# Depthwise convolution of layer 1: the last four strips made with taps on ScalarE, GpSimd and VectorE, like the first four

## The chip, the cores and the metric

The kernel runs on the eight cores of one Trainium2 chip. Each core takes one image of the batch of eight and works alone; no data goes between cores. The time of a run is that of the slowest core, in microseconds. A core has five engines with instruction streams of their own, which wait for each other by semaphores: TensorE (matmuls, into the PSUM banks), VectorE, ScalarE (activation functions, scaled copies), GpSimd, and SyncE, which issues the DMAs here.

## The reference

Two layers follow each other on an image of 64 x 64 pixels and 192 channels. Layer 0 is a projection, a depthwise 3 x 3 convolution, a state-space scan in two directions, a gate and an MLP. Layer 1 sends 96 channels through three dense convolutions and the other 96 through a norm, a projection, a depthwise 3 x 3 convolution with SiLU, and a selective scan in four directions:

```python
xr_n = _ln(xr, ln_g, ln_b)
xz = jnp.einsum('bhwc,ec->bhwe', xr_n, in_proj_w)
xi, z = (xz[..., :D_INNER], xz[..., D_INNER:])          # D_INNER = 192
xi = jax.nn.silu(_conv(xi, conv2d_w, conv2d_b, groups=D_INNER))
...
x_dbl = jnp.einsum('bkdl,kcd->bkcl', xs4, x_proj_w)     # four directions of xi
...
delta = jax.nn.softplus(jnp.einsum('bkrl,kdr->bkdl', dts, dt_proj_w) + dt_proj_b[None, :, :, None])
...
h = jnp.exp(d_t[..., None] * A) * h + (d_t * u_t)[..., None] * b_t[:, :, None, :]
```

The change concerns `_conv(..., groups=D_INNER)`: each of the 192 channels is convolved with nine weights of its own.

## The kernel before

**The order.** `order()` writes one list of steps, (name, index, part), for the whole kernel. Each engine goes through this list and issues what it has to do in each step, so the list sets every engine's program order; engines meet only by semaphores. Letters stand for stages: `c` is layer 0's gate and MLP, `e` the norm, in-projection and depthwise convolution of layer 1, `f` the projection to step sizes, B and C and the scan's inputs, `s` the scan, `d` the dense convolutions (woven into the scan), `g` and `h` the end.

**Strips and half strips.** The image is cut into eight strips of eight rows (512 pixels). The 192 channels are two halves `j` of 96 partitions. A half strip is 96 x 512. `e.ln(i)` makes the norm of strip i, `e.inproj(i)` projects it in four parts (two are written to the padded image `YE`, in the tensor SC; two are the gate, with a SiLU), and `e.conv(i)` has nine parts: 0 and 4 begin half 0 and half 1, parts 1 to 3 and 5 to 7 are VectorE's, part 8 is the SiLU and the DMA to `xcd`.

**Two ways to make a half strip.** `EARLY` is 4. For strips 0 to 3, ScalarE makes taps 7 and 8 (`side_taps`: one scaled copy with the bias into the output tile, one into `O8`), GpSimd adds the two (`side`, line 1800), and VectorE adds taps 0 to 6, one `scalar_tensor_tensor` each (line 1505), where each waits for the one before. The output tiles are four small buffers in XI and BRS. For strips 4 to 7, TensorE makes taps 0 to 4 with five matmuls against diagonal matrices `DG1` (in BRS, built by ten GpSimd instructions in `e.begin`) into one of two PSUM banks kept for it; VectorE makes tap 5 with a `tensor_scalar` (line 1698), taps 6 to 8 with line 1505, and adds the bank (a `tensor_tensor`, line 1502). The outputs are written to `C1`, in the tensor RB, where stage `f` reads them; their SiLU is done for two strips at once, and SyncE writes each pair to `xcd`.

**The order around the change.** The late strips are interleaved by hand with the first steps of stage `f`, whose long steps are ScalarE's (Relu, Abs, Exp, Ln) and GpSimd's (`f.soft` 2 and 3: one softplus add of 96 x 1024 each, line 1886). In `e.conv(i)` part 8, ScalarE waits for both halves of strip i, for every i; for i = 5 and 7 it then does the SiLU of the pair and preloads the Exp and Ln table. `f.drive` 0 and 2 are VectorE's products, 1 and 3 its subtractions. The list from strip 4 on reads (c and the two image copies are over):

```text
conv4.0 f.project0.0 inproj6.0 ln7.0 f.project0.1 conv4.1 f.steps0.0 inproj6.1 ln7.1 f.steps0.1 conv4.2
inproj6.2 f.steps0.2 ln7.2 conv4.3 f.steps0.3 inproj6.3 f.soft0.0 ln7.3 conv4.4 f.soft0.1 ln7.4 conv4.5
f.soft0.2 conv4.6 conv4.7 f.soft0.3 conv4.8 f.steps1.0 conv5.0 inproj7.0 f.steps1.1 conv5.1 inproj7.1
f.steps1.2 conv5.2 inproj7.2 f.steps1.3 conv5.3 f.drive0.0 inproj7.3 conv5.4 f.drive0.1 conv5.5 conv5.6
f.drive0.2 conv5.7 conv5.8 f.drive0.3 conv6.0 f.soft1.0 conv6.1 conv6.2 f.soft1.1 conv6.3 conv6.4
f.soft1.2 conv6.5 conv6.6 f.soft1.3 conv6.7 f.rest0.0 conv6.8 conv7.0 f.rest0.1 conv7.1 conv7.2
f.rest0.2 conv7.3 conv7.4 f.rest0.3 conv7.5 f.rest0.4 conv7.6 conv7.7 f.rest0.5 conv7.8 s0.0 ...
```

**The scan.** Its buffers (SC, BRS, PTS) lie where stage `e` has its tiles, so at `s0` SyncE waits for the end of `e` (the last SiLU among it) and then issues the scan's first reads: BRS (B and C rows), PTS (inputs), SC (step sizes). Then VectorE does a multiplication and a scan instruction for each of 328 units, and GpSimd a multiplication.

**Banks.** `Flow.take_banks` gives each matmul step a PSUM bank. From the late strips on, stage `f` has banks 0 to 2, the `e` steps that are left take two banks in turn, and `e.conv` has the other two.

Helpers record most operations, so in the profile a line is often that of a helper: 678 is every matmul, 1075 every activation, 1502 every `tensor_tensor` and 1505 every `scalar_tensor_tensor` of VectorE, 1929 every DMA of SyncE.

Of the kernel before, what the change touches and what calls it, by code (L numbers as in the profile page):

```python
# [42 lines left out]
NTAP = 6  # L43
PE_TAPS = 3

EARLY, LATE_TAPS = 4, 5


def e_taps(i):

    return 0 if i < EARLY else LATE_TAPS


def e_steps_before(m):

    return 24 * (NTAP - PE_TAPS) + sum(6 if q < 2 * EARLY else 9 - LATE_TAPS for q in range(m))

# [177 lines left out]
def emptied(name, i, p):  # L235
# [36 lines left out]
    if name == "e.inproj":  # L272
        return [("e_rows", 2 * i + p + 1) if p < 2 else ("e_zact", 2 * i + p - 1)]
    if name == "e.conv" and p in (0, 4) and e_taps(i):
        return [("half", 2 * i + p // 4 + 1)]
    if name == "f.project" and i % 2 == 0 and p < 2:
# [12 lines left out]
def released(name, i, p):  # L289
# [18 lines left out]
    "rim": {"a": 1, "d": 1, "e": 1},  # L308
    "diag": {"a": 3 * PE_TAPS, "e": 2 * LATE_TAPS},
    "taps": {"a": 24, "e": 2 * EARLY}, "side": {"a": 24, "e": 2 * EARLY}, "conv": {"a": 24, "e": 2 * (8 - EARLY)},  # L310
    "half": {"a": 24, "e": 16}, "silu": {"a": 8, "e": e_silus(7)},
# [44 lines left out]
class Flow:  # L356
# [13 lines left out]
    def take_banks(self, steps):  # L370
# [3 lines left out]
        free_from = [0] * NP  # L374
        for n, step in enumerate(steps):
            for j, (name, m) in enumerate(emptied(*step)):

                tail = tail or step[0] == "e.conv"
                if step[0] == "e.conv":
                    bank = NP + 2 + step[2] // 4  # L380
                elif tail and step[0][0] == "e":
                    bank = turn = NP + (turn - NP + 1) % 2
                elif step[0] == "h.base" and step[1] >= 6:

                    bank = NP + 2 * (step[1] % 2) + step[2] // 2
                elif step[0] == "a.conv":

                    bank = NPRE - 2 + step[1] % 2
                elif step[0][0] == "a":
                    bank = turn = (turn + 1) % (NPRE - 2)  # L390
                elif step[0][0] in "abce":
                    bank = turn = (turn + 1) % NPRE
                else:
                    bank = min(range(NP), key=free_from.__getitem__)
                    assert free_from[bank] <= n
                if bank < NP:
                    free_from[bank] = place[released(*step)]
                self.banks[step, j] = bank, last.get(bank)
                last[bank] = self.at(name, m, step[0][0])
# [37 lines left out]
class Tiles:  # L437


    def __init__(self, nc, A, ctx):  # L440
# [132 lines left out]
        self.wip, self.wig = br(384, 96), br(384, 96)  # L573
        self.DG1 = br(2 * LATE_TAPS * 96, 96).rearrange("p (t c) -> p t c", c=96)
        self.ZO = [br(1024, 96).rearrange("p (j n) -> p j n", j=2),
# [61 lines left out]
def strip(i):  # L637
# [8 lines left out]
    "d": [("d_xl", 8), ("d_c3", 8)],  # L646
    "e": [("silu", e_silus(7)), ("conv", 2 * (8 - EARLY)), ("side", 2 * EARLY), ("e_z", 8), ("e_p", 32)],
    "f": [("f_dt", 64), ("f_xp", 16), ("f_sp", 32), ("f_p1", 32), ("f_x2", 64)],
# [18 lines left out]
def tensor_steps(K, X):  # L667
# [33 lines left out]
    def a_conv(m, tap):  # L701
        i, j = divmod(m, 3)
        if tap == 0:
            if m == 0:
                pe.wait_ge(*X.at("diag", 3 * PE_TAPS, "a"))
                pe.wait_ge(*X.at("rim", 1, "a"))
# [191 lines left out]
    def e_inproj(i, e):  # L898
        if i == 0 and e == 0:
            pe.wait_ge(*X.at("e_wg", 1))  # L900
            pe.wait_ge(*X.at("diag", 2 * LATE_TAPS, "e"))
            pe.wait_ge(*X.at("rim", 1, "e"))
        pe.wait_ge(*X.at("e_xn", i + 1))
        pb = bank(("e.inproj", i, e))
        mm(pb[0:96, :], K.wig[:, e * 96:(e + 1) * 96], K.XN[i % 2], True, True).then_inc(S["e_p"], 1)

    def e_conv(i, p):
        if e_taps(i) and p in (0, 4):
            j = p // 4
            pe.wait_ge(*X.at("e_rows", 2 * min(i + 1, 7) + 2))  # L910
            pb = bank(("e.conv", i, p))
            for tap in range(e_taps(i)):
                t = mm(pb[0:96, :], K.DG1[:, j * LATE_TAPS + tap, :], tap_rows(K.YE[:, j], i, tap), tap == 0, tap == e_taps(i) - 1)
            t.then_inc(S["conv"], 1)

# [123 lines left out]
    def h_final(i, p):  # L1039
# [8 lines left out]
        if p % 2:  # L1048
# [4 lines left out]
          "c.mlp": c_mlp, "c.mlp2": c_mlp2, "d.conv1": d_conv1, "d.conv2": d_conv2, "d.conv3": d_conv3,  # L1053
          "e.begin": e_begin, "e.ln": e_ln, "e.inproj": e_inproj, "e.conv": e_conv,
          "f.project": f_project, "f.steps": f_steps, "f.rest": f_rest, "s": s_slot, "g.mean": g_mean, "g.var": g_var,
# [15 lines left out]
def scalar_steps(K, X):  # L1071
# [207 lines left out]
    def e_conv(i, p):  # L1279
        if p in (0, 4):  # L1280
            j = p // 4
            if i >= EARLY:
                return
            if i >= 2:
                ac.wait_ge(*X.at("xco", 32 * (i - 1)))
# [212 lines left out]
def vector_steps(K, X):  # L1498
# [14 lines left out]
    def merge_taps(m, x, pb, img, w, i):  # L1513
# [7 lines left out]
        v.wait_ge(*X.at("tap", m + 1))  # L1521
        v.wait_ge(*X.at("conv", m + 1, "a"))
        tt(x, x, pb[:, :], ADD).then_inc(S["half"], 1)
# [5 lines left out]
    def a_conv(m, tap):  # L1529
        i, j = divmod(m, 3)  # L1530
        if tap == 0:
            if m == 0:
                v.wait_ge(*X.at("diag", 3 * PE_TAPS, "a"))
                v.wait_ge(*X.at("rim", 1, "a"))
# [147 lines left out]
    def e_conv(i, p):  # L1682
# [3 lines left out]
        m, w, done = 2 * i + j, W1 + 9 * j, e_steps_before(2 * i + j)  # L1686
        x, taps = K.convolved(i, j), range(e_taps(i), 9 if e_taps(i) else 7)
        if q == 1:
            v.wait_ge(*X.at("rim", 1, "e"))
            v.wait_ge(*X.at("e_rows", 2 * min(i + 1, 7) + 2))  # L1690
            if i < EARLY:
                v.wait_ge(*X.at("side", m + 1, "e"))
        for tap in taps[(q - 1) * len(taps) // 3:q * len(taps) // 3]:
            if tap > taps[0]:
                v.wait_ge(S["more"], done + tap - taps[0])
            weight = K.V[0:96, w + tap:w + tap + 1]
            if i >= EARLY and tap == taps[0]:
                t = v.tensor_scalar(rows8(x), tap_rows(K.YE[:, j], i, tap), weight, K.vec("cdb", j), MUL, ADD)
            else:
                t = stt(rows8(x), tap_rows(K.YE[:, j], i, tap), weight, rows8(x), MUL, ADD)  # L1700
            t.then_inc(S["more" if tap < 6 or e_taps(i) else "half"], 1)
        if q == 3 and e_taps(i):
            v.wait_ge(S["more"], done + len(taps))
            v.wait_ge(*X.at("conv", m - 2 * EARLY + 1, "e"))
            tt(x, x, X.bank(("e.conv", i, 4 * j))[0:96, :], ADD).then_inc(S["half"], 1)

# [82 lines left out]
def gpsimd_steps(K, X):  # L1789
# [76 lines left out]
    def e_begin(_, p):  # L1866
        if p == 0:
            po.memset(K.dtw, 0.0).then_inc(S["f_wd"], 1)
        if p:
            for j, tap in itertools.product(range(2), range(LATE_TAPS)):  # L1870
                weight = K.V[0:96, W1 + 9 * j + tap:W1 + 9 * j + tap + 1]
                po.tensor_scalar(K.DG1[:, j * LATE_TAPS + tap, :], K.IDENT[0:96, 0:96], weight, 1.0,
                                 MUL, MUL).then_inc(S["diag"], 1)

    def e_conv(i, p):
        if p in (0, 4) and i < EARLY:
            side("e", 2 * i + p // 4, K.convolved(i, p // 4), K.O8[p // 4][0:96])
# [513 lines left out]
```

## Time and profile before

| what | value |
|---|---|
| median of 3 runs (lowest, highest) | 2609.06 us (2578.84, 2627.89) |
| the profiled execution | 2596.68 us |
| its span, slowest core (core 4) | 2594.7 us |
| spans of the eight cores | 2532.7 to 2594.7 us |
| busy on core 4: TensorE, VectorE, ScalarE, GpSimd | 75%, 71%, 48%, 55% |
| DMA | 319.94 MB, 123 GB/s in the mean |

The profile is of one execution, on the slowest core. Times of single instructions are read from timelines: an instruction's start, its length, and in brackets how long its engine had stood idle and what ended that. TensorE is called PE, VectorE DVE, ScalarE ACT, GpSimd POOL, SyncE SP. An fp32 matmul has two records.

### The profile page before, as it was taken

To read this page: it belongs to the slowest core of one execution; us is meant where nothing else is said; L and a number is where in the kernel's file an instruction comes from. 1 tells how busy PE (TensorE), PEld (TensorE's weight loads), DVE (VectorE), ACT (ScalarE), POOL (GpSimd) and SP (SyncE) were. 2 spreads that over 40 slices of the span, in tenths; PEclk is the share of its full clock that TensorE was granted. 3 is DMA by queue.
4 is the path that set the end of the run, shared out by engine and by line. 5 is a ranking of instruction groups with operands and counts; after the bars stand their busy time and mean duration, and the time that the engine had idled before them with its cause. 6 is when DMAs were issued, how large, how long until landed. Compare 5 with 4: busy or idle time off the path is not lost. (4 is left out here: it accounts for less than half of the span.)

```text
span 2594.7 us, 29468 instructions; the slowest of 8 cores (2532.7 to 2594.7 us)
## 1 busy us (share of the span) xinstructions
PE 1950.0 (75%) x9586; PEld 876.0 (34%) x9586; DVE 1834.9 (71%) x1539; ACT 1249.4 (48%) x2215; POOL 1417.6 (55%) x739
## 2 busy tenths in 40 slices
PE   7993989877899979567666665565678878756768
PEld 3552777763333323122111111111222222213315
DVE  3572444443222436599999999999999998998993
ACT  3552434331234456676665655654555554553542
POOL 1122555442101001367676777768898887877771
PEclk9885888787789989788887777676899898887775
DMA  3334222224213112646555555466645667567352
GB/s 87 117 115 70 89 95 86 86 83 154 91 49 107 33 43 86 187 131 177 139 151 156 141 152 148 122 178 159 154 129 144 151 161 176 137 162 178 93 141 71
DMA packets 174829, 319.94 MB, mean 123 GB/s; under 512 B 34220, under 2 KB 91800, under 8 KB 174680
## 3 DMA queue, kind: packets, MB, share of 16 engines
q1 hardware_dynamic: 174680, 318.07, 45.9%
q8 instruction: 79, 1.29, 0.2%
q14 instruction: 70, 0.57, 0.1%
HBM read 226.31 MB, written 91.68 MB: 123 GB/s over the span
## 5 line engine op out<-in xcount | busy, mean ns | idle before, releaser
L1894 POOL TENSOR_TENSOR SC<-SC,BRS 128x1024 f32<-128x1024 f32 x384 | 955.3, 2495 | 336.1 <-DVE SC L1750 240.4
L1750 DVE TENSOR_TENSOR_SCAN SC<-SC,CR,PU 128x1024 f32<-128x1024 f32 x244 | 572.6, 2347 | 46.5 <-ACT SC L1075 14.0
L678 PE MATMUL PU<-PTS,SELB 128*128 128x512 bf16 x656 | 244.5, 462 | 462.5 <-DVE SC L1750 442.9
L1075 ACT ACTIVATE SC<-SC,A 128x1024 f32<-128x1024 f32 x328 | 374.0, 1141 | 124.6 <-DMA SC<-dld 122.4
L1502 DVE TENSOR_TENSOR PU<-PU,BRS 128x1024 f32<-128x1024 f32 x328 | 397.1, 1211 | 24.0 <-PE PU L678 23.6
L678 PE MATMUL PY<-SC,CB 128*32 128x256 f32 x3072 | 292.6, 463 | 0.1
L678 PEld LDWEIGHTS PU<-PTS,SELB 128*128 128x128 bf16 x656 | 50.9, 102 | 679.5 <-issue 673.3
L678 PE MATMUL PU<-RA,RB 128*128 128x64 f32 (+3 forms) x774 | 248.4, 477 | 27.2 <-DVE RA L1502 26.5
L1750 DVE TENSOR_TENSOR_SCAN SC<-SC,PU 128x1024 f32<-128x1024 f32 x84 | 192.1, 2287 | 24.0 <-ACT SC L1075 13.3
L1839 POOL TENSOR_TENSOR RB<-RA,RB 128x768 f32<-128x768 f32 x64 | 116.2, 1816 | 161.2 <-issue 113.2
L678 PEld LDWEIGHTS PU<-RA,RB 128*128 128x128 f32 (+2 forms) x774 | 134.1, 222 | 124.6 <-issue 95.7
L678 PE MATMUL PB<-RA,PX 96*128 96x512 f32 x288 | 169.1, 677 | 0.6 <-ACT SC L1075 0.6
L678 PEld LDWEIGHTS PY<-SC,CB 128*32 128x32 f32 x3072 | 71.5, 120 | 227.6 <-issue 182.8
L1900 POOL TENSOR_TENSOR SC<-SC,BRS 128x1024 f32<-128x1024 f32 x56 | 132.0, 2357 | 11.6 <-ACT SC L1075 11.2
L1861 POOL TENSOR_TENSOR RA<-RA 128x1536 f32<-128x1536 f32 x8 | 27.4, 3420 | 201.3 <-DMA RA<-y0d 201.3
L1075 ACT ACTIVATE RA<-PB 32x128 f32<-32x128 f32 (+4 forms) x197 | 86.2, 438 | 87.6 <-PE PB L678 40.4
L1505 DVE SCALAR_TENSOR_TENSOR T<-RA,V,T 128x512 f32<-128x512 f32 x96 | 80.9, 843 | 64.2 <-POOL T L1800 61.6
L678 PE MATMUL PB<-RA,RB 128*128 128x64 f32 (+2 forms) x478 | 119.7, 403 | 1.9 <-issue 1.9
L1075 ACT ACTIVATE SC<-PB 128x512 f32<-128x512 f32 x112 | 61.8, 595 | 104.9 <-PE PB L678 80.9
L1075 ACT ACTIVATE RA<-PU 128x384 f32<-128x384 f32 (+2 forms) x194 | 74.7, 385 | 70.1 <-DVE PU L1502 46.3
L1800 POOL TENSOR_TENSOR T<-T,PX 128x512 f32<-128x512 f32 x24 | 31.7, 1321 | 137.7 <-ACT PX L1075 137.6
L1075 ACT ACTIVATE PU<-SC,A 128x1024 f32<-128x1024 f32 x56 | 62.5, 1116 | 88.9 <-DVE SC L1750 88.9
(285 smaller groups left out, 3275.3 us busy)
## 6 DMA issues: line engine op xcount, KB each, us to landing
SC<-dld SPq DMA_DIRECT2D x192, 512.0 KB
BRS<-bcd SPq DMA_DIRECT2D x64, 512.0 KB, 8.5
PTS<-ptd SPq DMA_DIRECT2D x288, 64.0 KB, 4.2
ptd<-RA SPq DMA_DIRECT2D x22, 576.0 KB, 4.0
y0d<-RA SPq DMA_DIRECT2D x64, 192.0 KB, 6.8
RA<-y0d SPq DMA_DIRECT2D x16, 768.0 KB, 6.3
yd<-YS SPq DMA_DIRECT2D x96, 128.0 KB, 3.8
tkd<-RB SPq DMA_DIRECT2D x32, 262.0 KB, 2.6
```

The lines of the kernel that those rows point to most:

```text
L678: return nc.tensor.matmul(out, w, x, start=start, stop=stop, skip_group_check=True)
L1075: return ac.activation(out, in_, f, **kw)
L1502: return v.tensor_tensor(out, a, b, op)
L1505: return v.scalar_tensor_tensor(out, a, s, b, op0, op1)
L1750: v.tensor_tensor_scan(h, a, x, 0.0 if first else K.CR[:, gi:gi + 1], MUL, ADD).then_inc(S["s_scan"], 1)
L1800: po.tensor_tensor(o, o, o8, ADD).then_inc(S["side"], 1)
L1839: po.tensor_tensor(K.MM[u % 2].rearrange("p (h t) -> p h t", h=6), K.EE[u % 2].rearrange("p (h t) -> p h t", h=6), K.GS[u % 2].unsqueeze(1 ...
L1861: po.tensor_tensor(K.Y0, K.Y0, K.Y1, ADD).then_inc(S["c_ysum"], 1)
L1894: po.tensor_tensor(K.HC[:, w % NHC, :], K.H[:, w % NH, :], K.BR[:, (w // 24) % NBR, 1, w % 2, :], MUL).then_inc(S["s_mulC"], 1)
L1900: po.tensor_tensor(K.H[:, w % NH, :], K.H[:, w % NH, :], K.BR[:, (w // 24) % NBR, 0, w % 2, :], MUL).then_inc(S["po_mul"], 1)
```

## The change

`LATE_TAPS` and `e_taps` go; all eight strips are made in the way of the first four. TensorE's `e_conv`, GpSimd's diagonals and the waits for them go; ScalarE's `side_taps` and GpSimd's `side` run for every half strip; VectorE makes seven taps for each. The places in the list stay: ScalarE's two taps and GpSimd's sum are issued in parts 0 and 4, where TensorE's matmuls were. The outputs of strips 4 to 7 still go to `C1`, their SiLU is still made in pairs, and the DMAs are the same. The 960 columns of `DG1` stay allocated. From strip 4 on, the remaining `e` steps take four banks in turn instead of two. Besides this the counts of the semaphores follow.

```diff
@@ -43,17 +43,12 @@
 NTAP = 6
 PE_TAPS = 3
 
-EARLY, LATE_TAPS = 4, 5
-
-
-def e_taps(i):
-
-    return 0 if i < EARLY else LATE_TAPS
+EARLY = 4
 
 
 def e_steps_before(m):
 
-    return 24 * (NTAP - PE_TAPS) + sum(6 if q < 2 * EARLY else 9 - LATE_TAPS for q in range(m))
+    return 24 * (NTAP - PE_TAPS) + 6 * m
 
 
 def e_silus(i):
@@ -271,8 +266,6 @@
         return [("vr", i + 1)]
     if name == "e.inproj":
         return [("e_rows", 2 * i + p + 1) if p < 2 else ("e_zact", 2 * i + p - 1)]
-    if name == "e.conv" and p in (0, 4) and e_taps(i):
-        return [("half", 2 * i + p // 4 + 1)]
     if name == "f.project" and i % 2 == 0 and p < 2:
         return [("f_xd", i + p + 1)]
     if name == "f.steps" and p < 4:
@@ -306,8 +299,7 @@
     **{f"tok{j}": {"a": 256, "h": 64} for j in range(2)},
     "weights": {"a": 32, "b": 16, "d": 48, "e": 16, "f": 48},
     "rim": {"a": 1, "d": 1, "e": 1},
-    "diag": {"a": 3 * PE_TAPS, "e": 2 * LATE_TAPS},
-    "taps": {"a": 24, "e": 2 * EARLY}, "side": {"a": 24, "e": 2 * EARLY}, "conv": {"a": 24, "e": 2 * (8 - EARLY)},
+        "taps": {"a": 24, "e": 16}, "side": {"a": 24, "e": 16},
     "half": {"a": 24, "e": 16}, "silu": {"a": 8, "e": e_silus(7)},
     "mean": {"g": 8, "e": 8}, "xm": {"g": 16, "e": 8}, "sq": {"g": 16, "e": 8},
     "var": {"g": 8, "e": 8}, "vr": {"g": 8, "e": 8}, "rstd": {"g": 8, "e": 8},
@@ -373,13 +365,11 @@
         place = {step: n for n, step in enumerate(steps)}
         free_from = [0] * NP
         for n, step in enumerate(steps):
+            tail = tail or step == ("e.conv", EARLY, 0)
             for j, (name, m) in enumerate(emptied(*step)):
 
-                tail = tail or step[0] == "e.conv"
-                if step[0] == "e.conv":
-                    bank = NP + 2 + step[2] // 4
-                elif tail and step[0][0] == "e":
-                    bank = turn = NP + (turn - NP + 1) % 2
+                if tail and step[0][0] == "e":
+                    bank = turn = NP + (turn - NP + 1) % 4
                 elif step[0] == "h.base" and step[1] >= 6:
 
                     bank = NP + 2 * (step[1] % 2) + step[2] // 2
@@ -571,7 +561,7 @@
         self.SQ1, self.RS1 = sc(512, 96), sc(512, 96)
         self.O8 = [sc(512) for _ in range(2)]
         self.wip, self.wig = br(384, 96), br(384, 96)
-        self.DG1 = br(2 * LATE_TAPS * 96, 96).rearrange("p (t c) -> p t c", c=96)
+        br(960)
         self.ZO = [br(1024, 96).rearrange("p (j n) -> p j n", j=2),
                    self.PTS[0:96, 0:1024].rearrange("p (j n) -> p j n", j=2)]
         self.CV = [XI[0:96, :, :, :].rearrange("p i a c -> p (i a c)")[:, strip(i)] for i in range(3)] + [br(512, 96)]
@@ -644,7 +634,7 @@
     "b": [("b_ysum", 64), ("b_y", 64), ("b_state", 64), ("b_dx", 64), ("b_cb", 64), ("b_exp", 128)],
     "c": [("c_x1", 16), ("c_mlp", 16), ("c_hs", 8), ("c_ysum", 8)],
     "d": [("d_xl", 8), ("d_c3", 8)],
-    "e": [("silu", e_silus(7)), ("conv", 2 * (8 - EARLY)), ("side", 2 * EARLY), ("e_z", 8), ("e_p", 32)],
+    "e": [("silu", e_silus(7)), ("side", 16), ("e_z", 8), ("e_p", 32)],
     "f": [("f_dt", 64), ("f_xp", 16), ("f_sp", 32), ("f_p1", 32), ("f_x2", 64)],
     "h": [("h_copy", 16), ("h_mm", 16), ("h_gate", 16)],
 }
@@ -702,7 +692,7 @@
         i, j = divmod(m, 3)
         if tap == 0:
             if m == 0:
-                pe.wait_ge(*X.at("diag", 3 * PE_TAPS, "a"))
+                pe.wait_ge(*X.at("diag", 3 * PE_TAPS))
                 pe.wait_ge(*X.at("rim", 1, "a"))
             pe.wait_ge(*X.at("a_rows", 3 * min(i + 1, 7) + 3))
             bank(("a.conv", m, 0))
@@ -898,20 +888,10 @@
     def e_inproj(i, e):
         if i == 0 and e == 0:
             pe.wait_ge(*X.at("e_wg", 1))
-            pe.wait_ge(*X.at("diag", 2 * LATE_TAPS, "e"))
             pe.wait_ge(*X.at("rim", 1, "e"))
         pe.wait_ge(*X.at("e_xn", i + 1))
         pb = bank(("e.inproj", i, e))
         mm(pb[0:96, :], K.wig[:, e * 96:(e + 1) * 96], K.XN[i % 2], True, True).then_inc(S["e_p"], 1)
-
-    def e_conv(i, p):
-        if e_taps(i) and p in (0, 4):
-            j = p // 4
-            pe.wait_ge(*X.at("e_rows", 2 * min(i + 1, 7) + 2))
-            pb = bank(("e.conv", i, p))
-            for tap in range(e_taps(i)):
-                t = mm(pb[0:96, :], K.DG1[:, j * LATE_TAPS + tap, :], tap_rows(K.YE[:, j], i, tap), tap == 0, tap == e_taps(i) - 1)
-            t.then_inc(S["conv"], 1)
 
     def f_project(p, part):
         kk, v = p // 8, p % 8
@@ -1051,7 +1031,7 @@
     do = {"a.turn": a_turn, "a.project": a_project, "a.conv": a_conv, "a.tokens": a_tokens, "b.setup": b_setup,
           "b.prepare": b_prepare, "b.mix": b_mix, "b.out": b_out, "c.gate": c_gate, "c.outp": c_outp,
           "c.mlp": c_mlp, "c.mlp2": c_mlp2, "d.conv1": d_conv1, "d.conv2": d_conv2, "d.conv3": d_conv3,
-          "e.begin": e_begin, "e.ln": e_ln, "e.inproj": e_inproj, "e.conv": e_conv,
+          "e.begin": e_begin, "e.ln": e_ln, "e.inproj": e_inproj,
           "f.project": f_project, "f.steps": f_steps, "f.rest": f_rest, "s": s_slot, "g.mean": g_mean, "g.var": g_var,
           "h.base": h_base, "h.final": h_final}
     return do
@@ -1279,9 +1259,7 @@
     def e_conv(i, p):
         if p in (0, 4):
             j = p // 4
-            if i >= EARLY:
-                return
-            if i >= 2:
+            if 2 <= i < EARLY:
                 ac.wait_ge(*X.at("xco", 32 * (i - 1)))
             ac.wait_ge(*X.at("e_rows", 2 * min(i + 1, 7) + 2))
             side_taps("e", 2 * i + j, 96, K.convolved(i, j), K.O8[j][0:96], 2, K.YE[:, j], W1 + 9 * j, K.vec("cdb", j), i)
@@ -1519,7 +1497,7 @@
             v.wait_ge(S["more"], n * m + q + 1)
         stt(rows8(x), tap_rows(img, i, 6), K.V[:, w + 6:w + 7], rows8(x), MUL, ADD).then_inc(S["tap"], 1)
         v.wait_ge(*X.at("tap", m + 1))
-        v.wait_ge(*X.at("conv", m + 1, "a"))
+        v.wait_ge(*X.at("conv", m + 1))
         tt(x, x, pb[:, :], ADD).then_inc(S["half"], 1)
 
     def a_begin(_, p):
@@ -1530,7 +1508,7 @@
         i, j = divmod(m, 3)
         if tap == 0:
             if m == 0:
-                v.wait_ge(*X.at("diag", 3 * PE_TAPS, "a"))
+                v.wait_ge(*X.at("diag", 3 * PE_TAPS))
                 v.wait_ge(*X.at("rim", 1, "a"))
             v.wait_ge(*X.at("a_rows", 3 * min(i + 1, 7) + 3))
         if tap == NTAP:
@@ -1684,25 +1662,17 @@
         if p == 8 or q == 0:
             return
         m, w, done = 2 * i + j, W1 + 9 * j, e_steps_before(2 * i + j)
-        x, taps = K.convolved(i, j), range(e_taps(i), 9 if e_taps(i) else 7)
+        x = K.convolved(i, j)
         if q == 1:
             v.wait_ge(*X.at("rim", 1, "e"))
             v.wait_ge(*X.at("e_rows", 2 * min(i + 1, 7) + 2))
-            if i < EARLY:
-                v.wait_ge(*X.at("side", m + 1, "e"))
-        for tap in taps[(q - 1) * len(taps) // 3:q * len(taps) // 3]:
-            if tap > taps[0]:
-                v.wait_ge(S["more"], done + tap - taps[0])
+            v.wait_ge(*X.at("side", m + 1, "e"))
+        for tap in range((q - 1) * 7 // 3, q * 7 // 3):
+            if tap:
+                v.wait_ge(S["more"], done + tap)
             weight = K.V[0:96, w + tap:w + tap + 1]
-            if i >= EARLY and tap == taps[0]:
-                t = v.tensor_scalar(rows8(x), tap_rows(K.YE[:, j], i, tap), weight, K.vec("cdb", j), MUL, ADD)
-            else:
-                t = stt(rows8(x), tap_rows(K.YE[:, j], i, tap), weight, rows8(x), MUL, ADD)
-            t.then_inc(S["more" if tap < 6 or e_taps(i) else "half"], 1)
-        if q == 3 and e_taps(i):
-            v.wait_ge(S["more"], done + len(taps))
-            v.wait_ge(*X.at("conv", m - 2 * EARLY + 1, "e"))
-            tt(x, x, X.bank(("e.conv", i, 4 * j))[0:96, :], ADD).then_inc(S["half"], 1)
+            stt(rows8(x), tap_rows(K.YE[:, j], i, tap), weight, rows8(x), MUL, ADD).then_inc(
+                S["more" if tap < 6 else "half"], 1)
 
     def f_begin(_, p):
         X.take_over(v, "c")
@@ -1866,14 +1836,9 @@
     def e_begin(_, p):
         if p == 0:
             po.memset(K.dtw, 0.0).then_inc(S["f_wd"], 1)
-        if p:
-            for j, tap in itertools.product(range(2), range(LATE_TAPS)):
-                weight = K.V[0:96, W1 + 9 * j + tap:W1 + 9 * j + tap + 1]
-                po.tensor_scalar(K.DG1[:, j * LATE_TAPS + tap, :], K.IDENT[0:96, 0:96], weight, 1.0,
-                                 MUL, MUL).then_inc(S["diag"], 1)
 
     def e_conv(i, p):
-        if p in (0, 4) and i < EARLY:
+        if p in (0, 4):
             side("e", 2 * i + p // 4, K.convolved(i, p // 4), K.O8[p // 4][0:96])
 
     def f_begin(_, p):
```

## Rows read from the trace of the kernel before

**Rows 1.** Spans and mean granted TensorE clock of two of the cores.

```profile
core 0: 2532.7 us, clock 0.834
...
core 4: 2594.7 us, clock 0.806
```

**Rows 2.** Page, busy time: us, share of the span, instructions.

```profile
PE 1950.0 (75%) x9586; PEld 876.0 (34%) x9586; DVE 1834.9 (71%) x1539; ACT 1249.4 (48%) x2215; POOL 1417.6 (55%) x739
```

**Rows 3.** Timeline of VectorE: start, length, operation, count, idle before it.

```profile
910.12 5.45 DVE L1505 SCALAR_TENSOR_TENSOR BRS<-SC,V,BRS 96x512 f32<-96x512 f32 x7 [3.91 <-POOL BRS L1800]
...
979.73 0.54 DVE L1698 TENSOR_SCALAR RB<-SC,V 96x512 f32<-96x512 f32 x1
...
1000.54 0.69 DVE L1502 TENSOR_TENSOR SC<-SC 96x512 f32<-96x512 f32 x1 [16.73 <-ACT SC L1075]
...
1001.72 4.29 DVE L1505 SCALAR_TENSOR_TENSOR RB<-SC,V,RB 96x512 f32<-96x512 f32 x3
1006.04 0.68 DVE L1502 TENSOR_TENSOR RB<-RB,PU 96x512 f32<-96x512 f32 x1
1006.65 1.85 DVE L1698 TENSOR_SCALAR RB<-SC,V 96x512 f32<-96x512 f32 x1
...
1011.48 1.22 DVE L1502 TENSOR_TENSOR RA<-T,RB 96x1024 f32<-96x1024 f32 x1
...
1036.96 0.68 DVE L1502 TENSOR_TENSOR RB<-RB,PU 96x512 f32<-96x512 f32 x1 [0.64 <-PE PU L678]
```

**Rows 4.** Timeline of ScalarE, early strips to the last SiLU.

```profile
907.24 0.80 ACT L1075 ACTIVATE BRS<-SC,V 96x512 f32<-96x512 f32 x1
...
908.55 0.67 ACT L1075 ACTIVATE RA<-PU,V 128x512 f32<-128x512 f32 x1
...
983.89 0.60 ACT L1075 ACTIVATE XI<-PB 128x512 f32<-128x512 f32 x1 [2.90 <-DMA xcd<-BRS]
...
1000.41 1.04 ACT L1075 ACTIVATE PX<-PX 96x1024 f32<-96x1024 f32 x1
...
1006.76 0.68 ACT L1075 ACTIVATE B<-PB,V 96x512 f32<-96x512 f32 x1 [3.23 <-DVE RB L1502]
...
1013.79 1.28 ACT L1075 ACT_TABLE_LOAD   x1
1015.08 1.06 ACT L1075 ACTIVATE PTS<-PTS 96x1024 f32<-96x1024 f32 x1
1018.53 1.91 ACT L1075 ACTIVATE RB<-RB 96x2048 f32<-96x2048 f32 x1 [2.39 <-DVE RB L1502]
...
1040.96 1.91 ACT L1075 ACTIVATE RB<-RB 96x2048 f32<-96x2048 f32 x1
```

**Rows 5.** Busy us by stretch: length; PE, PEld, DVE, ACT, POOL; PEclk, DMA.

```profile
1000.50:1043.80 43.30, 36.05 (x82) 13.33 (x80) 39.01 (x43) 29.91 (x35) 10.84 (x4) 0.92 0.31 93
...
1060.00:1200.00 140.00, 96.42 (x378) 31.66 (x377) 126.16 (x73) 100.61 (x158) 92.38 (x36) 0.84 0.58 158
```

**Rows 6.** Timeline of SyncE's queue after the last SiLU.

```profile
1043.98 3.66 SPq L1929 DMA_DIRECT2D BRS<-bcd  x4
```

**Rows 7.** Timeline of TensorE: one half strip's matmuls, and the scan's first.

```profile
971.55 4.46 PE L678 MATMUL PU<-SC,BRS 96*96 96x512 f32 x10
...
1057.96 1.86 PE L678 MATMUL PU<-PTS,SELB 128*128 128x512 bf16 x4 [18.94 <-DMA PTS<-ptd]
```

**Rows 8.** Timeline of GpSimd: a convolution add and two softplus adds.

```profile
908.73 1.26 POOL L1800 TENSOR_TENSOR BRS<-BRS,SC 96x512 f32<-96x512 f32 x1 [20.91 <-ACT SC L1075]
...
1002.66 2.80 POOL L1886 TENSOR_TENSOR T<-T,XT 96x1024 f32<-96x1024 f32 x1 [28.43 <-ACT XT L1075]
1005.42 2.79 POOL L1886 TENSOR_TENSOR T<-T,PX 96x1024 f32<-96x1024 f32 x1
```

**Rows 9.** Groups by line and shape, 950 to 1300: undisturbed softplus adds.

```profile
L1886 POOL TENSOR_TENSOR T<-T,RA 96x1024 f32<-96x1024 f32 x2 | 4.7, 2348 | 0.0
```

**Rows 10.** Core 0, VectorE on RB: lengths min/median/max, first and last start.

```profile
L1698 DVE TENSOR_SCALAR RB<-SC,V x8: 536/536/1862, 921.5 to 975.2; 96x512 f32<-96x512 f32 x8
```

## Prediction

> **What bounds the kernel now.** I read the spans of the cores first, then the page's busy times, then busy times by stretch, and last the engines' timelines from the second layer's convolution to the first scan step.
>
> The slowest of eight cores counts. Core 4 is the slowest, at 2594.7 us, and core 0 is 62 us shorter at a higher granted clock [rows 1]. Over the span TensorE has the largest busy share, 75%, but that is a mean over stages [rows 2]. The stage that the change touches lies between 979.7 us (VectorE's first instruction for strip 4, [rows 3]) and 1042.87 us, where ScalarE's last SiLU of 1.91 us ends [rows 4]. In its busy part, 1000.5 to 1043.8, VectorE works 39.0 of 43.3 us and TensorE 36.1, at a granted clock of 0.92 of the full 2.4 GHz [rows 5]. What matters is who waits: VectorE waits 16.73 us for ScalarE before 1000.54 and hardly at all from there until its last sum, which ends at 1037.64 after a wait for TensorE of 0.64 us [rows 3]. So from 1000.5 VectorE sets the pace, although TensorE is nearly as busy.
>
> The end of this stage carries on. SyncE reads the scan's B and C rows from 1043.98 on, after the last SiLU, since the scan takes the convolution's memory [rows 6]; TensorE waits 18.94 us for its first load, until 1057.96 [rows 7]. After that VectorE is busy 126 of 140 us [rows 5], so nothing downstream takes a delay back. The last SiLU's delay is the kernel's delay.
>
> **What is removed.** Forty matmuls with diagonals, five for each of eight half strips, in two records each: the ten records of one half strip take 4.46 us [rows 7], so all take 35.7 us of TensorE. Their diagonals (ten small GpSimd instructions, made early in the MLP stage) go as well. I count both at nothing: TensorE held VectorE up by 0.64 us only, and the diagonals are ready long before anyone reads them. If VectorE were not the cover, the gain would be at most TensorE's 35.7 us, but then VectorE's own added work comes out below it. On VectorE each half strip loses a tensor_scalar, three taps and a sum with PSUM. The in-projections and the last norm get four banks instead of two; nobody waits for those banks in this stretch, so nothing, and at most the 0.64 us.
>
> **What is added.** Per half strip of the last four strips ScalarE now makes two taps, GpSimd adds them and VectorE makes the other seven. The trace has exactly this for the early strips. ScalarE starts at 907.24, is free again at 908.55 (1.31 us), GpSimd's add takes 1.26 us from 908.73, VectorE starts at 910.12 and its seven taps are 5.45 us long [rows 3, 4, 8]. So a hand-off costs 2.88 us from ScalarE's start to VectorE's start, and seven taps about 5.4 us. No new DMA is issued and no queue of SyncE is passed; ScalarE gets 8 x 1.31 = 10.5 us and GpSimd 8 x 1.26 = 10.1 us more.
>
> One more price is in the rows. The three taps from 1001.72 take 4.29 us, although seven take 5.45, so one of them was held for about 2 us (4.29 less 3/7 of 5.45); GpSimd's softplus add runs at 1002.66 just then, and the next tensor_scalar (1006.65) takes 1.85 us, against 0.54 at 979.73, under the second add (1005.42, 2.79 us) [rows 3, 8]. Between them the sum with a PSUM operand at 1006.04 ran through the same add in 0.68 us [rows 3]. The adds themselves took 2.80 and 2.79 us, and 2.35 undisturbed [rows 8, 9]. So a tap with both inputs in SBUF and a GpSimd add run one after the other: an add that falls among taps takes its own length from VectorE, 2.35 us for a softplus add and 1.26 us for a convolution add. After the change no PSUM sum stands among the taps, so I charge every such add in full. The lower end is no charge, the upper the disturbed 2.80.
> The Trainium skill (SBUF — State Buffer, Who interferes with whom) has a rule that speaks against this change: a VectorE instruction with two SBUF inputs contends with a GpSimd instruction that reads SBUF, and the one that comes later blocks until the other is done. The trace agrees: the tap at 1001.72 and the add at 1002.66 ran in turn. By the rule every add among taps is paid in full and the sum is the +30 us below; by the stalls that already stand in the trace alone (1.95 for the held tap and 1.31 for the tensor_scalar, twice, 6.6 us) it would be +25.
>
> **The chain, step by step**, in the trace's time. Strip 4, first half: ScalarE stands idle for 2.90 us before 983.89, waiting for a DMA [rows 4]; the two side taps fit there, from about 980.9. VectorE starts at 983.8 instead of 979.73 and ends, with one norm subtraction between, near 989.8, well before 1000.54. This costs nothing; without that idle time it would push ScalarE's chain to the last norm by 1.31 us.
> Strip 4, second half: ScalarE's slot after the last norm is 1000.41 [rows 4]. VectorE starts at 1000.41 + 2.88 = 1003.3. Both softplus adds of the first pair fall in: 5.4 + 2 x 2.35 = 10.1, end 1013.4.
> Strip 5, first half: on ScalarE a wait for that half strip stands ahead (before, 3.23 us until 1006.76 [rows 4]), then two evictions (1.17, as below), then the side taps. 1013.4 + 1.17 + 2.88 = 1017.4; taps end 1022.8; two products of the first chain at about 1.2 us [rows 3]: 1025.2.
> Strip 5, second half: ScalarE, free at 1015.9, has ten evictions (twelve fill 1006.76 to 1013.79, so 0.58 each: 5.8), a table load and a SiLU of the gate (1013.79 to 1016.14, 2.35) [rows 4]: 1024.0, and + 2.88 = 1026.8, which is later than VectorE's 1025.2. Four taps, a product, three taps: 5.4 + 1.2, end 1033.4.
> Strip 6, first half: the SiLU of strips 4 and 5 and a table load stand ahead on ScalarE (1.91 at 1018.53, and 1.28 for a load as at 1013.79: 3.2) [rows 4], then 2.88: VectorE at 1039.5. Among its taps fall the other convolution add (1.26) and two softplus adds (4.7): end 1050.9. Second half, its add already made: 1056.3.
> Strip 7: ScalarE waits for strip 6, so 2.88 again: 1059.2. First half 5.4 + 1.26: 1065.8. Second half: 1071.2. SiLU of the pair, its table loaded during the wait, 1.91: 1073.1.
> Before it was 1042.87, so **+30.2 us**. VectorE's own share: 1037.64 to 1071.2, of which the longer taps are about 13, the exposed hand-offs about 16 and the adds about 5 more than now; 3.3 us come back, since now a table load and other ScalarE work lie between 1037.64 and 1040.96 [rows 3, 4].
>
> Ends of the unknown costs: with no stall at all the 12 us charged fall away, +18. With adds at 2.80 (+3), the hand-offs of strips 6 and 7, second halves, exposed too (2 x 2.88) and some 3 us of evictions waiting for a slower TensorE, +42.
>
> **Rivals.**
> *Stalls or hand-offs lighter or heavier than charged*: +18 (about 2621) or +42 (about 2645), as above. For the first speaks that TensorE's long idle time frees ScalarE's order a little; against it the 4.29 us row.
> *A colder TensorE makes it worse than 2%.* Without the matmuls TensorE idles more from 980 on. If it came into the scan at the lower level, 1.2 GHz, its 96.4 us at 0.84 in 1060 to 1200 [rows 5] would be 162, more than the stretch holds: +22, together +52. It decides once TensorE's work in a stretch passes VectorE's 126 us. Against it: now too TensorE idles 18.94 us right before the scan [rows 7] and the stretch still has 0.84.
> *Faster: the granted clock pays it back.* Core 0, at 0.834, is 62 us shorter than core 4, at 0.806 [rows 1]. Matmul work falls by 35.7 of 1950 us, 1.8%; if the clock rose by as much, 0.015, that would be 0.015 / 0.028 x 62 = 33 us, about 2600 in all, and it ends on the faster side from 30 us on. Against it: core 0 leads already by 58 us when the strips begin (its first tensor_scalar starts at 921.5 [rows 10], core 4's at 979.7), so the clock earns its time before the matmuls that go, and VectorE paces what follows.
>
> **Numbers.** The sum is made on the profiled execution, 2596.68 us (2 us around its span): 2626.9. The median of the three runs is 2609.06 and they spread from 2579 to 2628. I take the mean of the four times, 2603, plus 30: **2633 us**. Chances: +30 with its neighbourhood 0.60, lighter 0.16, heavier 0.12, beyond 2% by a colder TensorE or a chain that I don't see 0.09, paid back by the clock 0.03. The cases from +18 to +42 give 2621 to 2645; with the spread of single runs, some 20 us either way, 2604 to 2664. About 2% (52 us) is what a measurement of this kernel can tell from no change: faster 0.02, within 0.86, slower 0.12.
>
> **What would show it.** Right: in the changed profile seven taps of about 0.75 us per half strip at line 1505, one tap of 2 to 3 us under each GpSimd add, VectorE idle five times for 1.6 to 5 us until GpSimd's add from strip 4's second half on, the last SiLU near 1073, and the scan's span unchanged. Wrong: taps that don't stretch (then +18), the scan's start moving less than the SiLU, a granted clock in the scan's first 140 us far from 0.84, or a longer wait of VectorE for ScalarE before the last norm (then the side taps did not fit into the idle 2.90 us).

## The result and the profile after

Over 22 runs each, the changed kernel takes 2610.31 us in the median (2592.89 to 2653.93) and the kernel before 2582.61 us (2564.99 to 2627.89). The ratio is **1.0116, 95% interval 1.0095 to 1.0137**: some 30 us slower, within 2%. The medians are over all runs; the ratio leaves out the runs in a slower state that some executions of either show.

To find where it went I measure a stage from the end of strip 3's last tap to the end of the last SiLU. It does not depend on how fast layer 0 was on a core, and that differs by up to 58 us between the cores. In the kernel before, strip 3's last seven taps, on VectorE's timeline of core 4, are:

```profile
974.36 5.45 DVE L1505 SCALAR_TENSOR_TENSOR BRS<-SC,V,BRS 96x512 f32<-96x512 f32 x7 [1.26 <-POOL BRS L1800]
```

They end at 979.81 and the last SiLU ends at 1042.87 [rows 4]: 63.06 us, and 63.0 to 63.2 on all eight cores. The changed kernel's profiled execution has a span of 2602.0 us on core 6. Its VectorE timeline, which answers to [rows 3]:

```profile
944.33 5.45 DVE L1483 SCALAR_TENSOR_TENSOR BRS<-SC,V,BRS 96x512 f32<-96x512 f32 x7 [1.26 <-POOL BRS L1770]
953.83 1.53 DVE L1483 SCALAR_TENSOR_TENSOR RB<-SC,V,RB 96x512 f32<-96x512 f32 x2 [4.06 <-POOL RB L1770]
...
971.14 0.69 DVE L1480 TENSOR_TENSOR SC<-SC 96x512 f32<-96x512 f32 x1 [11.38 <-ACT SC L1055]
973.90 9.38 DVE L1483 SCALAR_TENSOR_TENSOR RB<-SC,V,RB 96x512 f32<-96x512 f32 x7 [2.08 <-POOL RB L1770]
987.36 5.45 DVE L1483 SCALAR_TENSOR_TENSOR RB<-SC,V,RB 96x512 f32<-96x512 f32 x7 [4.08 <-POOL RB L1770]
...
996.79 3.10 DVE L1483 SCALAR_TENSOR_TENSOR RB<-SC,V,RB 96x512 f32<-96x512 f32 x4 [1.60 <-POOL RB L1770]
...
1009.41 15.64 DVE L1483 SCALAR_TENSOR_TENSOR RB<-SC,V,RB 96x512 f32<-96x512 f32 x14 [5.02 <-POOL RB L1770]
1027.99 11.70 DVE L1483 SCALAR_TENSOR_TENSOR RB<-SC,V,RB 96x512 f32<-96x512 f32 x14 [2.93 <-POOL RB L1770]
```

After the last norm (971.14) VectorE waits five times for GpSimd's sum, 15.7 us in all. Of the five blocks of taps behind these waits three are stretched: seven taps alone take 5.45 us, here once 9.38, and fourteen, which would take 10.82 us undisturbed (5.37 from the first of seven to the start of what follows, as from 987.36 to 992.73, and 5.45 for the other seven), take 15.64 and 11.70. ScalarE's timeline shows the other side of the waits, and the end:

```profile
953.68 0.60 ACT L1055 ACTIVATE XI<-PB 128x512 f32<-128x512 f32 x1 [1.41 <-DMA xcd<-BRS]
...
983.32 0.68 ACT L1055 ACTIVATE B<-PB,V 96x512 f32<-96x512 f32 x1 [7.87 <-DVE RB L1483]
...
1025.09 0.81 ACT L1055 ACTIVATE RB<-SC,V 96x512 f32<-96x512 f32 x1 [10.91 <-DVE RB L1483]
...
1039.72 1.91 ACT L1055 ACTIVATE RB<-RB 96x2048 f32<-96x2048 f32 x1 [5.83 <-DVE RB L1483]
```

VectorE's last half strips and ScalarE's first taps for the next take turns in waiting: 7.87 and 10.91 us on one side, 4.08 and 2.93 on the other. The last SiLU ends at 1041.63, so the stage takes 91.85 us; on the eight cores 91.7 to 91.9. **The stage is 28.7 us longer**, and this is the kernel's 30 us within its interval (24.5 to 35.4 us of 2582.6). Busy time by stretch, as in [rows 5] (length; PE, PEld, DVE, ACT, POOL; granted clock; DMA):

```profile
971.10:1041.60 70.50, 20.00 (x26) 6.07 (x26) 53.23 (x56) 37.85 (x48) 20.18 (x11) 0.55 0.19 56
...
1060.10:1200.10 140.00, 93.66 (x361) 31.39 (x365) 122.93 (x70) 99.92 (x157) 91.12 (x35) 0.82 0.57 153
```

TensorE now has 20 us of work in 70, and its granted clock fell to 0.55 in the mean there, near the lower of its two levels, 1.2 GHz. The scan's first 140 us are as before, 0.82 and 123 us of VectorE against 0.84 and 126 [rows 5]. From the last SiLU to the scan's first multiplication it is 17.3 us in the mean of the cores, before 18.2.

### The profile page after: what moved, and what is told of

It reads as the page before. It is cut to its first block and busy times, and to the rows that moved or that the text cites. A ratio compares the mean times of both kernels' runs of the same rounds, so it can differ in the third digit from the quotient of the medians.

```text
span 2602.0 us, 29238 instructions; the slowest of 8 cores (2553.7 to 2602.0 us)
## 1 busy us (share of the span) xinstructions
PE 1859.6 (71%) x9414; PEld 845.1 (32%) x9506; DVE 1853.0 (71%) x1555; ACT 1258.6 (48%) x2231; POOL 1429.4 (55%) x737
## 5 line engine op out<-in xcount | busy, mean ns | idle before, releaser
L668 PE MATMUL PU<-PTS,SELB 128*128 128x512 bf16 x568 | 219.9, 462 | 482.7 <-DVE SC L1720 443.9
L668 PE MATMUL PU<-RA,RB 128*128 128x64 f32 (+3 forms) x774 | 224.7, 442 | 30.1 <-DVE RA L1480 27.4
L668 PEld LDWEIGHTS PU<-RA,RB 128*128 128x128 f32 (+2 forms) x774 | 124.3, 208 | 115.6 <-issue 85.7
L668 PE MATMUL PB<-RA,CB 96*96 96x512 f32 x128 | 86.8, 766 | 34.5 <-ACT RA L1055 21.2
L1720 DVE TENSOR_TENSOR_SCAN SC<-PU,CR,SC 128x1024 f32<-128x1024 f32 x44 | 102.5, 2329 | 4.3 <-ACT PU L1055 1.5
```

Of the source, the lines that this page charges most:

```text
L668: return nc.tensor.matmul(out, w, x, start=start, stop=stop, skip_group_check=True)
L1720: v.tensor_tensor_scan(h, a, x, 0.0 if first else K.CR[:, gi:gi + 1], MUL, ADD).then_inc(S["s_scan"], 1)
```

## The experiments

All are read by the same stage: 63.1 us before, 91.8 after.

**1. The hand-offs.** In the changed kernel, ScalarE's and GpSimd's part of each half strip is moved ahead in the list:

```diff
-    first += merged(mlp[mlp_end:], chain[0])
+    late = merged(mlp[mlp_end:], chain[0])
+    for step, ahead in ((("e.conv", 4, 4), ("f.project", 0, 0)), (("e.conv", 5, 0), ("f.soft", 0, 1)),
+                        (("e.conv", 5, 4), ("e.conv", 4, 8)), (("e.conv", 6, 0), ("e.conv", 5, 5)),
+                        (("e.conv", 6, 4), ("e.conv", 5, 5)), (("e.conv", 7, 0), ("e.conv", 5, 8)),
+                        (("e.conv", 7, 4), ("e.conv", 5, 8))):
+        late.remove(step)
+        late.insert(late.index(ahead), step)
+    first += late
```

> The changed kernel with ScalarE's two taps and GpSimd's sum of every late half strip issued earlier in the list (strip 4's second half right behind its first, strip 5's before the softplus steps and before the wait of conv4.8, strips 6 and 7's before the wait of conv5.8). Stage meant: from the end of strip 3's last tap to the end of the last SiLU, 63.1 us before, 91.8 after. Theory (VectorE paces, and 15.7 us of its idle time are exposed hand-offs): the five idle times of 1.6 to 5 us go, up to four convolution adds of 1.26 us now fall among taps instead, so the stage takes 76 to 82 us and the kernel gains 10 to 15 us on the changed one. Rival (VectorE's longer taps and the port alone make the slowdown, the idle times only mirror ScalarE's own chain): ScalarE's work moves the same waits elsewhere and the stage stays at 88 to 92 us.

The stage takes 79.7 to 80.0 us on the eight cores, and the kernel is at 1.0064 of the kernel before (1.0036 to 1.0091), from 1.0116: some 13 us, within the 10 to 15 expected. VectorE's taps on core 3:

```profile
966.25 0.69 DVE L1488 TENSOR_TENSOR SC<-SC 96x512 f32<-96x512 f32 x1 [10.60 <-ACT SC L1063]
966.86 16.68 DVE L1491 SCALAR_TENSOR_TENSOR RB<-SC,V,RB 96x512 f32<-96x512 f32 x14
...
985.85 3.09 DVE L1491 SCALAR_TENSOR_TENSOR RB<-SC,V,RB 96x512 f32<-96x512 f32 x4
...
989.99 5.09 DVE L1491 SCALAR_TENSOR_TENSOR RB<-SC,V,RB 96x512 f32<-96x512 f32 x3
...
997.22 25.58 DVE L1491 SCALAR_TENSOR_TENSOR RB<-SC,V,RB 96x512 f32<-96x512 f32 x28
```

No block of taps waits for GpSimd after the last norm. The gain is 12.0 of the 15.7 us, because GpSimd's sums now fall among taps: three taps from 989.99 take 5.09 us, where three alone take 2.31. The rival is out: the idle time was the order's, not a chain of ScalarE's.

**2. TensorE before the change.** The kernel before, with one of the five matmuls; taps 1 to 4 of strips 4 to 7 are left out:

```diff
-            for tap in range(e_taps(i)):
-                t = mm(..., tap == 0, tap == e_taps(i) - 1)
+            for tap in range(1):
+                t = mm(..., True, True)
```

> The kernel before with one matmul of five per late half strip; taps 1 to 4 are left out of strips 4 to 7. Theory (VectorE paces the late strips, TensorE's matmuls are covered): stage 62 to 63.2 us against 63.1, the 0.64 us wait for TensorE at the end goes at most. Rival (TensorE at 36 of 43 us is as much the bound): 28 us of matmuls less give a stage of 45 to 55 us.

The stage takes 59.7 to 60.0 us, 3.3 less. Neither number was right: TensorE does not pace the stage (that would be 45 to 55), but its matmuls were not wholly covered either. The end shows where they counted; VectorE and then ScalarE, on core 0:

```profile
1006.39 0.68 DVE L1502 TENSOR_TENSOR RB<-RB,PU 96x512 f32<-96x512 f32 x1
```

```profile
1007.11 1.91 ACT L1075 ACTIVATE RB<-RB 96x2048 f32<-96x2048 f32 x1 [0.98 <-DVE RB L1502]
```

The last SiLU follows VectorE's last sum at once. Before, it began 3.3 us after that sum (1037.64 to 1040.96, [rows 3, 4]), since ScalarE was still at evictions of stage `f`, whose matmuls stood behind those with the diagonals (the last ten records of these run from 1032.40 to 1036.85, the matmul for the first eviction below from 1036.69), and loaded its table after them. ScalarE of the kernel before, core 4:

```profile
1037.97 0.59 ACT L1075 ACTIVATE RA<-PB 96x512 bf16<-96x512 f32 x1 [2.89 <-PE PB L678]
1039.06 0.59 ACT L1075 ACTIVATE RA<-PB 96x512 bf16<-96x512 f32 x1 [0.49 <-PE PB L678]
1039.67 1.28 ACT L1075 ACT_TABLE_LOAD   x1
```

Behind the last norm the stage became 3.9 us shorter: these 3.3 us, and the 0.64 that VectorE had waited for TensorE. Ahead of it, it became 0.6 us longer: with fewer matmuls the last norm came 21.4 us after strip 3 in the mean of the cores, against 20.8.

**3. The softplus adds, after.** The changed kernel with GpSimd's first four softplus adds made over 8 of 1024 columns; the rest of those sums is left out:

```diff
-            po.tensor_tensor(K.R0[u % NR], K.R0[u % NR], K.LG[u % NL], ADD)...
+            n = 8 if u < 4 else 1024
+            po.tensor_tensor(K.R0[u % NR][:, 0:n], K.R0[u % NR][:, 0:n], K.LG[u % NL][:, 0:n], ADD)...
```

> The changed kernel with GpSimd's first four softplus adds cut from 1024 to 8 columns; the rest of those four sums is left out. Theory (taps and adds shut each other out): the seven taps that took 9.38 us take 5.5, the fourteen that took 15.64 take about 12 (the convolution add is still among them), the stage falls from 91.8 to about 84. Rival (taps were slowed by something else): 91 to 92.

The stage takes 83.8 to 84.0 us. VectorE on core 6:

```profile
961.32 5.45 DVE L1483 SCALAR_TENSOR_TENSOR RB<-SC,V,RB 96x512 f32<-96x512 f32 x7 [2.08 <-POOL RB L1770]
...
992.90 11.70 DVE L1483 SCALAR_TENSOR_TENSOR RB<-SC,V,RB 96x512 f32<-96x512 f32 x14 [5.02 <-POOL RB L1770]
```

9.38 us became 5.45 and 15.64 became 11.70: 3.93 us for each pair of adds, so **1.97 us for each softplus add among taps**. What is left in 11.70, over 10.82, is 0.88 us for the one convolution add in it; one tap takes 1.64 us there, against 0.75.

**4. TensorE after the change.** The changed kernel with the forty matmuls kept, into the banks that they had; nothing reads them. Against the kernel before, ScalarE, GpSimd and VectorE are changed and TensorE isn't:

```diff
 def e_conv(i, p):
-            if i >= EARLY:
-                return
-            if i >= 2:
+            if 2 <= i < EARLY:
...
-        x, taps = K.convolved(i, j), range(e_taps(i), 9 if e_taps(i) else 7)
+        x, taps = K.convolved(i, j), range(7)
```

> The changed kernel with TensorE still making the forty matmuls against the diagonals, into the banks they had; nothing reads them. Theory (TensorE is off the path, its idle time costs only about 0.6 us in evictions that wait for slower matmuls ahead of the last norm): stage 91 to 92.5 us, the last norm 20.8 us after strip 3 instead of 21.3. Rival (a colder TensorE is a good part of the slowdown): stage 88 or less.

The stage takes 90.6 to 91.8 us: five cores are at 91.6 to 91.8, and three at 90.6 to 90.7, where the last norm came 18.9 us after strip 3 instead of 20.6 to 20.8. In the rest the norm came 0.6 us earlier than after the change, as expected. The three were earlier because of TensorE's granted clock in the 18.8 us after strip 3. Here it is on cores 0 and 1 (length; PE, PEld, DVE, ACT, POOL; granted clock; DMA):

```profile
929.60:948.40 18.80, 15.59 (x37) 5.97 (x36) 5.75 (x8) 17.08 (x26) 1.26 (x1) 1.00 0.34 98
...
940.50:959.30 18.80, 15.41 (x33) 5.89 (x32) 5.75 (x8) 15.65 (x23) 1.26 (x1) 0.91 0.34 98
```

It was 1.00 on the three cores, where the matmuls in that stretch, two records each, took 1.02 to 1.12 us instead of up to 1.92 and ScalarE's evictions waited less for them; 0.91 on the other five, as on all eight cores before the change; and 0.74 to 0.75 after the change. TensorE had stood idle for 3.2 to 3.4 us just before on all eight, so what kept the clock up on three of them stays open. From the last norm to the last SiLU the granted clock was 0.76 to 0.81 here, against 0.55 after the change. So a busier TensorE gives back at most 1.2 us of 28.7, all of it from the earlier last norm, and the two runs of this kernel, 2618.94 and 2629.88 us, show no gain in the whole.

The last SiLU follows VectorE's last tap at once here too, with its table loaded during the wait, although all matmuls with the diagonals are made. On core 0 the taps end at 1018.32, and ScalarE has:

```profile
1018.36 1.91 ACT L1075 ACTIVATE RB<-RB 96x2048 f32<-96x2048 f32 x1 [3.19 <-DVE RB L1503]
```

**5. The longer taps.** The changed kernel with VectorE making taps 3 to 6 only in strips 4 to 7; taps 0 to 2 of those strips are left out:

```diff
-        for tap in range((q - 1) * 7 // 3, q * 7 // 3):
+        taps = range(7) if i < EARLY else range(3, 7)
+        for tap in taps[(q - 1) * len(taps) // 3:q * len(taps) // 3]:
```

> The changed kernel with VectorE making taps 3 to 6 only in strips 4 to 7; taps 0 to 2 of those strips are left out. Three taps of 0.77 us less per half strip. Theory (VectorE's longer taps are on the path wherever ScalarE or the last norm does not start the half strip): six half strips lose 2.3 us each on the path (strip 4's first half lies before the last norm, strip 5's first half before a slot of ScalarE), so the stage falls from 91.8 to about 78 us. Rival (the taps lie in the shade of ScalarE's and GpSimd's hand-offs): 86 to 91 us.

The stage takes 77.7 to 78.0 us: 13.9 us for three taps a half strip in six half strips (6 x 2.31), as expected. Where ScalarE begins a half strip, the shorter taps before it only lengthen the wait (core 2):

```profile
988.19 1.53 DVE L1483 SCALAR_TENSOR_TENSOR RB<-SC,V,RB 96x512 f32<-96x512 f32 x2 [3.93 <-POOL RB L1771]
```

It was 1.60 us with seven taps.

**6. The softplus adds, before.** The kernel before with the edit of experiment 3:

> The kernel before with the same first four softplus adds cut from 1024 to 8 columns; the rest of those sums is left out. VectorE's four stalls of 1.3 to 2 us go. Theory (TensorE, which ends 0.64 us behind VectorE, takes over as the bound): the stage falls by 0 to 2 us only, to 61 to 63, and VectorE then waits for TensorE. Rival (the stalls are on the path before the change too): 56.5 us.

The stage takes 59.3 to 59.6 us, 3.7 less, between the two numbers. VectorE's four stalls (6.6 us) go, and TensorE takes over late; core 7:

```profile
989.65 0.68 DVE L1502 TENSOR_TENSOR RB<-RB,PU 96x512 f32<-96x512 f32 x1 [1.72 <-PE PU L678]
...
995.02 0.68 DVE L1502 TENSOR_TENSOR RB<-RB,PU 96x512 f32<-96x512 f32 x1 [1.89 <-PE PU L678]
```

So the kernel before has two engines close to the bound: relieving either alone gives 3 to 4 us. After the change the same adds cost 7.9 us.

**7 and 8. Sums in PSUM.** The kernel before, where VectorE's taps go straight into TensorE's bank, so that a tap has one operand in SBUF and no closing sum is needed; the bias goes into the SiLU, and strip 6 has the banks that the in-projection leaves. Once with four matmul taps and five on VectorE, once with five and four:

```diff
-EARLY, LATE_TAPS = 4, 5
+EARLY, LATE_TAPS = 4, 4
...
-                    bank = NP + 2 + step[2] // 4
+                    bank = NP + 2 * (step[1] != 6) + step[2] // 4
...
-                pair = K.C1[:, :, (i - 1) * 512:(i + 1) * 512]
-                t = act(pair, pair, ACT.Silu)
+                for j in range(2):
+                    pair = K.C1[:, j, (i - 1) * 512:(i + 1) * 512]
+                    t = act(pair, pair, ACT.Silu, bias=K.vec("cdb", j))
...
+            y = X.bank(("e.conv", i, 4 * j))[0:96, :] if i >= EARLY else x
+            last = tap == taps[-1]
+            stt(rows8(x if last else y), tap_rows(K.YE[:, j], i, tap), weight, rows8(y), MUL, ADD)...
```

> The kernel before, but VectorE adds its taps straight into the bank that TensorE filled (the last one writes the output), TensorE makes four taps and VectorE five, the bias moves into the SiLU (one per half, two per pair), and strip 6 uses the two banks that the in-projection has left. A tap then has one operand in SBUF only, and the tensor_scalar and the closing sum go. Theory (VectorE paces, adds block only taps with both inputs in SBUF): no tap is stretched under a GpSimd add, VectorE needs 3.9 us per half strip, TensorE 0.9 less than before, the stage falls from 63.1 to 55 to 58 us, the kernel by 0.2 to 0.3%. Rival (any tap is held by an add, or the bank's turn-around from VectorE back to TensorE holds both up): 62 us or more.

> As the kernel with sums in PSUM, but with five matmul taps and four on VectorE. Theory: VectorE needs 3.1 us per half strip, TensorE as much as before and is now the bound: stage 58 to 62 us. Rival: VectorE alone counts, 50 to 52 us.

With four matmul taps the kernel is at **0.9946 of the kernel before (0.992 to 0.9972)**, so it is faster than both. On core 2 strip 3's last taps begin at 936.93, so end at 942.38, and the last SiLU ends at 1000.12: 57.7 us, and 57.7 to 57.9 on all eight cores, 5.4 less than before and as expected. The kernel's gain was not: 0.2 to 0.3% was expected, and 0.54% (0.28 to 0.8%), 14 us, was measured. Over the runs that the ratio uses, the mean span of the eight cores fell by 6.5 us, near the stage's 5.4; why the slowest core gained more stays open. VectorE and GpSimd there:

```profile
964.37 3.11 DVE L1506 SCALAR_TENSOR_TENSOR PU<-SC,V,PU 96x512 f32<-96x512 f32 x4
967.51 0.74 DVE L1506 SCALAR_TENSOR_TENSOR RB<-SC,V,PU 96x512 f32<-96x512 f32 x1
968.18 3.11 DVE L1506 SCALAR_TENSOR_TENSOR PU<-SC,V,PU 96x512 f32<-96x512 f32 x4
```

```profile
965.88 2.36 POOL L1884 TENSOR_TENSOR T<-T,XT 96x1024 f32<-96x1024 f32 x1 [29.09 <-ACT XT L1075]
968.20 2.35 POOL L1884 TENSOR_TENSOR T<-T,PX 96x1024 f32<-96x1024 f32 x1
```

Both adds run among the taps, and neither side is held: four taps take 3.11 us and the adds 2.36 and 2.35. With five matmul taps, on core 0, the last taps begin at 936.77 and the last SiLU ends at 1001.39: 59.2 us, within what was expected, with VectorE waiting 2.27 us for TensorE before each half of strip 7; that kernel has one run, 2567.53 us, so only its stage is compared.

## Why the prediction was right, and where it was not

**Right in direction, in size and, but for the matmuls, in mechanism.** +30.2 us were forecast for the last SiLU, 28.7 came, and the kernel's ratio gives 30. VectorE paced the stage and nothing after it took the delay back. The hand-offs were right to about 0.1 us: its starts and ends leave VectorE idle for 2.1, 4.0, 1.6, 4.9 (with a subtraction of 1.2 us that it does not name) and 2.9 us, and 2.08, 4.08, 1.60, 5.02 and 2.93 are in the trace, and experiment 1 takes them away. That the taps lie on the path is shown by experiment 5; the 13 us charged for the longer ones were not measured alone. Strip 4's first half did fit into ScalarE's wait for the DMA (1.41 us of it are left).

**Mis-sized: the adds among taps.** The step charged each add at its own length, 2.35 and 1.26 us, 12.0 in all. They cost 3.93 + (15.64 + 11.70 - 2 x 10.82) = 9.6, which is four times 1.97 and twice 0.88. The right price stood in [rows 3]: the held tap there was 1.95 us over its time. The rows show where the rest of the add went: it began at 1002.66, beside the second of the three taps (1002.50 to 1003.25), and the third ended 0.55 us after it (1005.46 to 1006.01), where a whole tap takes 0.75 [rows 3, 8].

**Wrong in its reason: the matmuls counted at nothing, 0.64 us at most.** The step took them for covered because VectorE waited only 0.64 us for TensorE. In the kernel before they were not: experiment 2 shows 3.3 us for four fifths of them, and most of it is ScalarE's, whose evictions ahead of the last SiLU waited for TensorE. The sum has these 3.3 us as "coming back" at the end, put down to a table load and other work of ScalarE; it did not see that the load stood behind those evictions. It took no harm from that: with VectorE so much later, ScalarE is done in time with or without the matmuls, and in experiment 4, with all forty in place, the last SiLU begins 0.04 us after VectorE's last tap. That the matmuls' other price in the kernel before did not change the sum was luck.

**Small and not charged:** the last norm 0.5 us later (20.8 to 21.3 in the means of the cores), which experiments 2 and 4 tie to TensorE having become idle and its granted clock lower there. With -2.4 for the adds and +0.5 here the sum of 30.2 is 28.3, against 28.7.

**The level was off by 20 us.** 2633 was the mean of four times plus 30; 22 runs put the kernel before at 2583, so the four happened to lie high: two of them, 2609.06 and 2627.89, are more than 1.5% above the fastest of the 22. The range, 2604 to 2664, held 2610 near its lower end because it allowed for the spread of single runs.

**The rivals.** The colder TensorE: in the stage its clock did fall, to 0.55, but experiment 4, with 0.76 to 0.81 there, prices that at 1.2 us or less, and the scan began at 0.82. The clock paying it back: in the profiled executions the mean granted clock of the eight cores is 0.819 after and 0.823 before, so nothing was given back.

## What to carry to other kernels

Moving work from an engine that looks busiest to three others pays only if the engine that gets most of it has room at that place: here VectorE had 4 us free of 43. Where a chain passes ScalarE, GpSimd and VectorE, price the way from the first start to the last start (2.88 us here) each time that an engine's queue puts it behind a wait for the step before, and issue the first links early. And let VectorE add into PSUM where GpSimd works on SBUF at the same time.

## What was not expected of the hardware

A tap with one operand in PSUM is not held by a GpSimd add at all (3.11 us for four taps under two adds), and the add is not either (2.35 instead of 2.80), while with both operands in SBUF each softplus add costs VectorE 1.97 us; ahead of experiment 7 only the sum with PSUM in [rows 3] spoke for that. And TensorE after idle time, here in the changed kernel, core 6:

```profile
962.96 1.02 PE L668 MATMUL PU<-SC,BRS 96*96 96x512 f32 x2
...
971.88 2.02 PE L668 MATMUL PU<-SC,BRS 96*96 96x512 f32 x2 [7.04 <-DVE SC L1480]
```

The same two records take 2.02 us after 7.04 us of idle time and 1.02 without it, and with a granted clock of 0.55 from the last norm to the last SiLU this cost next to nothing, since nobody waits for TensorE there. Ahead of the last norm, where ScalarE does, it shows: the norm came 18.9 us after strip 3 at a granted clock of 1.00 (three cores of experiment 4), 20.6 to 20.9 at 0.91 (the other five, and before the change), and 21.2 to 21.6 at 0.74 to 0.82 (after the change, and experiment 2).
